# Feature products of a recommendation tower: whole tiles in one two-bank PSUM tensor instead of half tiles in two

### Which function is being tuned?

```python
e = jnp.stack([tbl_0[ids[:, 0]], ..., tbl_26[ids[:, 26]]], axis=1)   # 2048 x 27 x 128
z = jnp.einsum('bnd,bmd->bnm', e, e)[:, i, j]                        # i, j: triu_indices(27, k=1), 351 products
h = jnp.concatenate([z, dense_ctx], axis=1)                          # 2048 x 367
h = jnp.maximum(h @ W_top1 + b_top1, 0.0)                            # 512
h = jnp.maximum(h @ W_top2 + b_top2, 0.0)                            # 256
y = h @ W_top3                                                       # 1
```

### Which lines change?

A unit becomes a whole tile: 128 samples, two units in a pair. Its products go to one `ps_g` of 4 KB in a partition, which takes the two banks that two tensors had before, and the unit is copied out by 8 copies on each engine, most of 27x224 elements, where two units had 16 of 27x112. High and low part are made for 128 samples at a time (128x896 elements instead of 128x448). The orders of TensorE, ScalarE and VectorE are adapted: turn B1 comes ahead of the products of tile A, and VectorE's score 0 ahead of unit 0.

```diff
--- before.py
+++ after.py
@@ -17,7 +17,7 @@
 QUAD = 32
 QUADS = P // QUAD
 SLOT = 7
-SETS = 16
+SETS = 32
 UNIT = SETS * QUADS
 UNITS = WIDE // UNIT
 TABLE_CHUNKS = [8] * 8 + [10] * 2
@@ -89,7 +89,7 @@
         inter_l = sb("inter_l", [P, SLOT, WIDE], fp32r)
 
         ps_t = [stack.enter_context(nc.psum_tensor(f"ps_t{i}", [P, 4 * P], fp32)) for i in range(3)]
-        ps_g = [stack.enter_context(nc.psum_tensor(f"ps_g{i}", [P, SETS, QUAD], fp32)) for i in range(2)]
+        ps_g = stack.enter_context(nc.psum_tensor("ps_g", [P, SETS, QUAD], fp32))
         ps_h = [stack.enter_context(nc.psum_tensor(f"ps_h{i}", [P, 2 * WIDE], fp32)) for i in range(2)]
         ps_rows = stack.enter_context(nc.psum_tensor("ps_rows", [P, 4 * P], fp32))
 
@@ -133,7 +133,7 @@
                     n = min(SLOT, FEATURES - q * SLOT)
                     b = u * UNIT + j * SETS
                     last = copy(inter[QUAD * q:QUAD * q + FEATURES, 0:n, b:b + SETS],
-                                ps_g[u % 2][QUAD * j:QUAD * j + FEATURES, :, q * SLOT:q * SLOT + n]
+                                ps_g[QUAD * j:QUAD * j + FEATURES, :, q * SLOT:q * SLOT + n]
                                 .rearrange("p c m -> p m c"))
             last.then_inc(done, 1)
 
@@ -266,7 +266,7 @@
                 for c in range(SETS):
                     for j in range(QUADS):
                         one = emb[:, u * UNIT + j * SETS + c, 0:FEATURES]
-                        last = nc.tensor.matmul(ps_g[u % 2][QUAD * j:QUAD * j + FEATURES, c, 0:FEATURES],
+                        last = nc.tensor.matmul(ps_g[QUAD * j:QUAD * j + FEATURES, c, 0:FEATURES],
                                                 one, one, start=True, stop=True)
                 last.then_inc(unit_done, 1)
 
@@ -293,8 +293,7 @@
                 last.then_inc(layer2_done, 1)
 
             def pair(g, final=False):
-                multiply(2, g - 1)
-                multiply(3, g - 1)
+                multiply(1, g - 1)
                 look_up_even(2, g)
                 look_up_odd(3, g)
                 transpose(0, 0, g)
@@ -314,10 +313,9 @@
                 transpose(0, 4, g)
                 layer2(0, g - 1)
                 transpose(1, 0, g)
+                transpose(1, 1, g)
                 multiply(0, g)
                 layer2(1, g - 1)
-                transpose(1, 1, g)
-                multiply(1, g)
                 transpose(1, 2, g)
                 if not final:
                     look_up_even(0, g + 1)
@@ -338,9 +336,8 @@
             transpose(0, 4, 0)
             pe.wait_ge(pads_zero, 1)
             transpose(1, 0, 0)
+            transpose(1, 1, 0)
             multiply(0, 0)
-            transpose(1, 1, 0)
-            multiply(1, 0)
             transpose(1, 2, 0)
             look_up_even(0, 1)
             look_up_odd(1, 1)
@@ -352,8 +349,7 @@
                 pair(g)
             g = PAIRS - 1
             pair(g, final=True)
-            multiply(2, g)
-            multiply(3, g)
+            multiply(1, g)
             for c in range(H_CHUNKS):
                 layer1(c, g)
             for s in range(2):
@@ -381,8 +377,8 @@
             def split_high(u, g):
                 if u == 0:
                     act.wait_ge(ctx_in, 16 * g + 16)
-                act.wait_ge(unit_out_act, g * UNITS + (u + 3))
-                act.wait_ge(unit_out_dve, g * UNITS + (u + 3))
+                act.wait_ge(unit_out_act, g * UNITS + (u + 2))
+                act.wait_ge(unit_out_dve, g * UNITS + (u + 2))
                 nc.scalar.copy(inter_h[:, :, unit_of(u)], inter[:, :, unit_of(u)]).then_inc(inter_high, 1)
 
             def layer1_act(c, g):
@@ -401,20 +397,16 @@
 
             def tile_b(g):
                 copy_tile(1, 0, g)
+                copy_tile(1, 1, g)
                 unit(0, g)
-                copy_tile(1, 1, g)
+                copy_tile(1, 2, g)
                 split_high(0, g)
-                unit(1, g)
-                copy_tile(1, 2, g)
-                split_high(1, g)
                 copy_tile(1, 3, g)
                 copy_tile(1, 4, g)
 
             def last_units(g):
-                unit(2, g)
-                split_high(2, g)
-                unit(3, g)
-                split_high(3, g)
+                unit(1, g)
+                split_high(1, g)
 
             def pair(g):
                 last_units(g - 1)
@@ -435,7 +427,7 @@
                 tile_b(g)
 
             act.dma_start(ids_sb[:, 2 * LARGE:], ids[:, 2 * LARGE:]).then_inc(ids_rest, 16)
-            act.sem_inc(unit_out_act, 2)
+            act.sem_inc(unit_out_act, 1)
             act.sem_inc(turn_out, PAIR_TURNS)
             act.sem_inc(layer2_out, 2)
             act.sem_inc(looked_up, 2)
@@ -515,26 +507,22 @@
                                                accum_out=y_sb[:, bass.ds(2 * g + s, 1)]).then_inc(layer3_out, 1)
 
             def pair(g, final=False):
-                unit(2, g - 1)
-                unit(3, g - 1)
-                split_low(2, g - 1)
-                split_low(3, g - 1)
+                unit(1, g - 1)
+                split_low(1, g - 1)
                 for k in range(4, SMALL):
                     compare(k, g)
                 if not final:
                     compare(0, g + 1)
                     compare(1, g + 1)
+                score(0, g - 1)
                 unit(0, g)
-                score(0, g - 1)
                 split_low(0, g)
-                unit(1, g)
                 score(1, g - 1)
                 if not final:
                     compare(2, g + 1)
                     compare(3, g + 1)
-                split_low(1, g)
-
-            dve.sem_inc(unit_out_dve, 2)
+
+            dve.sem_inc(unit_out_dve, 1)
             nc.vector.memset(emb[:, :, FEATURES:QUAD], 0.0).then_inc(pads_zero, 1)
             dve.wait_ge(rows_made, 2)
             nc.vector.tensor_copy(ps_rows[:, 0:18], row_int[:, :]).then_inc(rows_made, 1)
@@ -567,19 +555,15 @@
                 split_weights(j)
             unit(0, 0)
             split_low(0, 0)
-            unit(1, 0)
             compare(2, 1)
             compare(3, 1)
-            split_low(1, 0)
             dve.wait_ge(weights_in, 16 * 4)
             with dve.Fori(1, PAIRS - 1) as g:
                 pair(g)
             g = PAIRS - 1
             pair(g, final=True)
-            unit(2, g)
-            split_low(2, g)
-            unit(3, g)
-            split_low(3, g)
+            unit(1, g)
+            split_low(1, g)
             score(0, g)
             score(1, g)
```

### Where does the old version spend its time?

One profiled execution on the slowest core, in us unless ns is written; L12 is line 12 of the kernel. 1 busy time (PEld: TensorE's weight loads), 2 busy tenths in 40 slices (PEclk: granted clock), 3 DMA queues, 4 the chain that ended last, 5 costly groups with the idle time before them and its releaser, 6 DMA issues.

```text
span 406.5 us, 14596 instructions
## 1 busy us (share of the span) xinstructions
PE 345.4 (85%) x6288; PEld 325.1 (80%) x6288; DVE 307.8 (76%) x436; ACT 180.1 (44%) x458; POOL 267.2 (66%) x280
## 2 busy tenths in 40 slices
PE   0775656799889999899989998999999997999566
PEld 0665646699779998899879988899889986999565
DVE  5799887667599687987798679967898778863731
ACT  2354173532347236631555335722663155523731
POOL 6788777777777777777777777777777777500000
PEclk9999898599999999999999999999999999999869
DMA  7997269433422432333333342354233333200000
GB/s 171 271 278 276 52 187 98 102 89 84 94 67 74 98 94 62 81 94 86 82 78 81 87 94 63 78 99 94 63 79 94 85 83 81 56 0 4 3 2 1
DMA packets 24232, 37.23 MB, mean 92 GB/s; under 512 B 6672, under 2 KB 17552, under 8 KB 24208
## 3 DMA queue, kind: packets, MB, share of 16 engines
q1 hardware_dynamic: 15360, 18.92, 19.3%
q0 software_dynamic: 8704, 17.84, 18.7%
q10 hardware_dynamic: 144, 0.12, 0.1%
HBM read 36.85 MB, written 0.01 MB: 91 GB/s over the span
## 4 chain that ended last, share of the span: by engine, by line
PE 56%; DVE 25%; issue 10%; ACT 6%; DMA 1%; DVEq 0%; SPq 0%; ACTq 0%
PE ps_t L244 26%; DVE onehot L483 16%; PE ps_h L283 12%; PE ps_g L269 8%; PE ps_h L291 7%; DVE inter L135 5%; PE ps_t L259 3%; ACT inter L135 3%; DVE table_l L491 1%; ACT inter_h L386 1%; ACT emb L373 1%; DVE inter_l L506 1%; DMA hid<-w 1%; DVE hid L511 1%; DVE hid L514 0%
## 5 line engine op out<-in xcount | busy, mean ns | idle before, releaser
L229 POOL DMA_INDIRECT rows<-tbl,ids_sb x272 | 266.3, 979 | 84.0 <-issue 81.4
L483 DVE TENSOR_TENSOR onehot<-ids_wide,ps_rows 128x2048 fp32r<-128x2048 int32 (+1 forms) x80 | 190.0, 2391 | 41.3 <-PE ps_t L244 37.0
L244 PE MATMUL ps_t<-onehot,table_h 128*128 128x256 f32 x672 | 174.8, 297 | 29.8 <-DVE table_l L491 14.8
L244 PE MATMUL ps_t<-onehot,table_l 128*128 128x256 f32 x672 | 169.7, 290 | 0.0
L244 PEld LDWEIGHTS ps_t<-onehot,table_h 128*128 128x128 f32 x672 | 133.5, 199 | 34.3 <-issue 20.6
L244 PEld LDWEIGHTS ps_t<-onehot,table_l 128*128 128x128 f32 x672 | 133.7, 199 | 0.0
L135 DVE COPY inter<-ps_g 27x112 f32<-27x112 f32 (+1 forms) x256 | 67.1, 262 | 33.4 <-PE ps_g L269 30.1
L135 ACT COPY inter<-ps_g 27x112 f32<-27x112 f32 (+1 forms) x256 | 62.0, 242 | 42.7 <-PE ps_g L269 39.8
L269 PE MATMUL ps_g<-emb 128*27 128x27 f32 x4096 | 55.1, 197 | 22.6 <-issue 10.9
L269 PEld LDWEIGHTS ps_g<-emb 128*27 128x27 f32 x4096 | 46.8, 107 | 32.9 <-issue 28.3
L366 ACT COPY emb<-ps_t 128x512 f32<-128x512 f32 x40 | 31.5, 803 | 67.4 <-PE ps_t L244 67.2
(11 more groups left out here) (22 smaller groups left out, 71.7 us busy)
## 6 DMA issues: line engine op xcount, KB each, us to landing
ids_wide<-ids_small SPq DMA_DIRECT2D x80, 128.0 KB, 3.3
rows<-tbl,ids_sb POOLq DMA_INDIRECT x272
stage<-small SPq DMA_DIRECT2D x8, 512.0 KB, 9.0
stage<-small SPq DMA_DIRECT2D x2, 640.0 KB, 6.3
hid<-w SPq DMA_DIRECT2D x5, 256.0 KB, 6.7
w_sb<-w SPq DMA_DIRECT2D x2, 256.0 KB, 7.2
w_sb<-w SPq DMA_DIRECT2D x1, 512.0 KB, 4.4
inter<-dense_ctx SPq DMA_DIRECT2D x8, 32.0 KB
```

Source lines behind the costliest of these rows:

```text
L229: nc.gpsimd.indirect_dma_start(rows[:, s, i, :], None, large_tables[i], bass.IndirectOffsetOnAxis(ap=ids_sb[:, t * LARGE + i:t * LARGE + i ...
L244: last = nc.tensor.matmul(to, part[:, CHUNK_AT[k] + c, :], onehot[:, k % 2, c, :], start=(c == 0 and part is table_h), stop=(c == TABLE_CH ...
L483: nc.vector.tensor_tensor(onehot[:, k % 2, 0:n, :], ids_wide[:, k % IDS, :].unsqueeze(1).to_broadcast([P, n, WIDE]), ps_rows[:, first:firs ...
```

### How long did it take before?

| | |
|---|---|
| time, median of 3 | 410.79 us (410.72 to 412.58) |
| the profiled execution | 408.31 us, its span 406.5 us |
| mean granted TensorE clock | 0.962 |
| TensorE busy | 345.4 us (85%) |
| VectorE busy | 307.8 us (76%) |
| GpSimd busy | 267.2 us (66%) |
| ScalarE busy | 180.1 us (44%) |
| products into ps_g (L269) | 4096 matmul instructions, 55.1 us |
| copies from ps_g (L135) | VectorE 256, 67.1 us; ScalarE 256, 62.0 us |

### Faster or slower?

New time over old: 1.0186, so slower.

| | before | changed |
|---|---|---|
| median of 18 runs | 409.62 us (406.64 to 412.58) | 418.82 us (413.32 to 421.11) |
| profiled execution, its span | 408.31 us, 406.5 us | 419.49 us, 417.7 us |
| ratio | | 1.0186, 95% interval 1.0152 to 1.0220 |
| VectorE busy | 307.8 us | 287.6 us |
| ScalarE busy | 180.1 us | 157.6 us |

The change makes the kernel slower by 1.9%, about 7.6 us (0.0186 times 409.6). The ratio leaves disturbed runs out, so it is smaller than the quotient of the two medians.

A forecast was written before the change was run, and what follows sets the result against it. TensorE was taken to bound the middle, waiting there on the chain to compare 4. Five middle periods +4.5 us, start -2.0 and tail -0.2 summed to +2.3 us, 413.1 us, range 409.3 to 416.6.

The forecast's parts named there:

- Middle, +0.9 us a period: Middle pairs: compare 4 starts near 0.9 us later, so each of five periods grows by 0.9, +4.5 us.
- a copy of 224 elements at 0.38 us: VectorE copies to inter: 224 elements put at about 0.38 us, from 266 ns for 112 and 424 ns for 256.
- eight copies in 3.1 us: Copies to inter behind the feature products: eight, two of them of 192 elements, take 3.1 us.
- high and low part at 1.0 and 1.1 us: Splits behind the copies: high part from 568 ns per half tile to about 1.0 us, low from 620 to 1.1.
- a chain of 5.4 us: From the second group's products to compare 4: hand-overs 0.1, copies 3.1, high part 1.0, low part 1.1; 5.4 us.
- VectorE free just in time: Middle period: VectorE ends its earlier work at 211.0, just in time for the copies.
- Last pair enough slack: First and last pair: enough slack, from slower look-ups at 0.86 of the clock, to hide the 0.9 us growth.
- the tail -0.2 us: End of the kernel: the tail's chain is about equal, -0.2 us.
- Start -2.0 us: Second pair's look-up 0: the ScalarE copy of tile B it waits for moves ahead of eight copies, -2.0 us.

### Why the time rose by 1.9% where 0.6% was forecast

The prediction was slower, 413.1 us or +2.3 us over 410.8, at most 416.6. Measured were 418.82 us and +1.86%, about 7.6 us. The direction and the middle of the kernel were right; both ends were not.

**The main cause, in two parts.** First, the middle periods: 0.87 us each over the four that are alike, 4.3 us in all if the one before them grew as much. The products of a whole tile cannot be copied while they run, and copies, high part and low part of 128 samples then follow each other before one-hot compare 4, on which TensorE waits. Second, the ends: the 256 products of tile A now stand in one row. In code that is run for the first time TensorE idles inside them for 1.69 us (the loop's first iteration) and 1.98 us (the last pair) until instructions have been fetched, and layer 2 behind them takes 3.36 and 3.60 us instead of 1.92. With that order alone put into the kernel before (products of tile A in one row, turn B1 ahead of them), it became slower by 0.81% (0.35 to 1.28), 3.3 us, with the middle period at 44.05 us against 43.99.

That 4.3 and 3.3 make just the 7.6 measured is partly luck. The order alone stands for neither the whole loss at the ends nor only for it: from the end of compare 9 in the last pair to the end of the kernel it cost 1.3 us (39.3 against 38.0), the change as a whole 3.5 us (41.5). The rest there, 2.2 us, has no run of its own, but the lost overlap can make it: with nothing but the copies of tile B's first half delayed in the kernel before until all of tile B's products were done, the same stretch took 42.4 us in one execution. Of the 11.2 us between the two profiled executions 4.3 lie in the middle, 1.5 ahead of anything that was changed, and 5.4 at the ends.

**Middle, +0.9 us a period: right.** The steps were a copy of 224 elements at 0.38 us (measured 381 ns), eight copies in 3.1 us (3.09), high and low part at 1.0 and 1.1 us (0.94 and 1.10), a chain of 5.4 us (5.28), VectorE free just in time (it idles 0.77 us before the copies). The middle period of a pair went from 43.99 to 44.86 us. The Trainium skill, "VectorE: DVE Perf Modes", section on the TRN2 errata, says that an instruction that reads SBUF pays a fixed cost once for its tile, so that larger tiles spread it. The trace agrees for the low part: 1104 ns for 128x896 elements, 140 ns less than two of 128x448 at 622 ns. It did not help the period, as the one split has to wait for all the copies.

**What the middle is made of.** In the kernel before, delaying the copies of tile B's first half until all of tile B's products were done, and nothing else, lengthened the period by 2.09 us. So the lost overlap costs about 2.1 us and the rest of the change gives about 1.2 back, as the copies of a tile take 3.09 us instead of 4.41. In the changed kernel with each large copy made as two small ones they took 3.62 us and the period was 45.45 us: 0.59 us of the 1.2 is the size of the copies, and the rest goes with the order in which they follow each other. Splitting in halves again, in the changed kernel, brought the period to 44.33 us: 0.53 of the 0.87 us is the price of splitting 128 samples at a time, and could have been kept out.

**Last pair enough slack, and the tail -0.2 us: the first half right, the second wrong.** Up to look-up 4 of the last pair nothing was lost (46.00 us against 46.06). From there to the end it took 57.82 us against 54.05, +3.77. From the start of tile A's products to that of tile B's it is 10.76 us against 8.89 (the gap of 1.98 us, and layer 2 in 3.60 us instead of 1.92), from there to layer 1 9.13 against 8.30; of the rest, 0.67 us lie ahead of tile A's products and 0.37 us in layer 1. The kernel before has a gap in tile B's products as well (1.54 us), but behind it VectorE and ScalarE were copying unit 2, the first half of tile B; with one shared tensor nothing could be copied, and the gap of 2.27 us lies on the path.

**Start -2.0 us: won and given back.** Look-up 0 of the second pair did start 2.07 us earlier, counted from compare 8 of the first (17.78 against 19.85 us). Then the 32 look-up instructions took 6.38 us instead of 5.54, at a lower clock (granted from 60 to 70 us: 0.74 against 0.83), and the products of tile B 9.68 us instead of 9.11, as their two gaps came to 5.88 us instead of 5.05; of the 2.07 us 0.4 was left at look-up 4. In the next stretch, the loop's first iteration, 2.93 us were lost where 0.9 was forecast. A gap stands ahead of layer 2 there in both kernels (1.62 us before, 1.69 now), but layer 2 behind it takes 3.36 us instead of 1.92.

**The step that failed** is the one on the ends: that the first and last pair have enough slack, that the tail's chain is about equal (-0.2 us), and that the -2.0 us of the start stand. They were priced by durations of the same instructions in their old order, -2.2 us together. Measured were 5.4 us lost at the ends in the two traces, and 3.3 us if the middle's 4.3 are taken from the 7.6 of all runs. The prediction counted the reorder on TensorE only as an earlier B1, and did not ask what 512 instructions in 3.9 us do in code that is not yet at hand.

That the supply of instructions makes the gaps can be read from the traces. Over the six kernels there are 40 gaps of more than 0.7 us inside the products, and each ends 1.1 to 1.6 us after a 16 KB packet of the instruction queue q8 has ended; from 117 to 340 us q8 carries nothing, and no gap is longer than 0.12 us. In the changed kernel the two gaps in the first pair's tile B stand behind 103 and 231 recorded products, 128 products or 256 instructions apart. In the last pair the gap comes behind 219 of tile A's 256 products in the changed kernel, in it with splits of 64 samples, and in it with copies of 27x112. GpSimd's gathers have ended by then. No run put other instructions in the row to test it from that side. The Trainium skill, "Runtime: NRT & Kernel Launch", section Instruction fetch mechanics, says that instructions are streamed in blocks of 256 and that crossing a block is mostly hidden. The blocks agree with the trace; in the changed kernel gaps of 1.3 to 3.7 us were not hidden, and there the measurement decides.

Why layer 2 is slow behind some gaps and not behind others stays open. Behind a gap of 2.28 us it ran at a granted clock of 0.50, 1.2 of 2.4 GHz; behind one of 2.48 us, and behind one of 1.62 us, it took 1.92 us.

### What carries over to other kernels?

When a change joins two units into one, price the overlap first: what was copied while the next products ran now waits for all of them, and each stage behind (copy, round, subtract) should still be cut so that the second engine can start on what the first has finished. Look twice at long rows of very short instructions in prologue, epilogue or a loop's first iteration. Longer instructions between them hid one transfer of instructions in the last pair of the kernel before; in its loop's first iteration they did not (a gap of 1.62 us), but layer 2 kept its 1.92 us. A period read from the middle of the loop says nothing of the two ends, which have to be read by themselves.

### What did the runs show of the hardware?

- Two successive VectorE copies of 27x112 from PSUM that read the same partitions, and write the same, took 0.44 us together, 0.23 each over sixteen; with the partitions written changing from copy to copy they start 0.27 to 0.28 us apart. ScalarE likewise: sixteen in 3.18 us against twice 2.02 us.
- 256 products (512 instructions of TensorE) take 3.5 to 4.2 us in the loop from its second iteration on; in code run once, and in the loop's first iteration, they had gaps of up to 4.7 us within.
- Each of the 40 gaps over 0.7 us inside the products ended 1.1 to 1.6 us after a 16 KB packet on the instruction queue q8 had ended. From 117 to 340 us the loop ran without any packet on q8.
- Behind such a gap the granted clock was 0.50 for 4.1 us of full work, 1.2 of 2.4 GHz, and eight layer-2 instructions took 3.71 us instead of 1.92. It does not follow every time: with splits of 64 samples a gap of 2.48 us stood in the last pair, and layer 2 behind it took 1.92 us of the chain.
